# Embedding by tiles of 128 tokens, batch norm statistics from q, k and v in PSUM

### What is the reference?

```python
# embedding: for n = 2, 3, 4 a rolling hash of n tokens picks a row of a table
combined = concat([table_n[hash_n(x)] for n in (2, 3, 4)])   # [16, 256, 3*128]
h = combined @ proj_w.T + proj_b

# attention
spike(x) = floor(clip(x, 0, 4) + 0.5)
xs  = spike(layernorm(h))
qkv = xs @ Wqkv.T                                            # 3*128 channels
mu, var = qkv.mean(axis=(0, 1)), qkv.var(axis=(0, 1))        # over all 4096 tokens
qkv = (qkv - mu) * rsqrt(var + EPS) * gamma + beta
q, k, v = spike(qkv[0]), spike(qkv[1]), spike(qkv[2])        # 8 heads of 16
att = spike(q @ k.T)                                         # per batch row and head
h = h + spike(att @ v * scale) @ Wproj.T + bproj

# experts: softmax over 32, top 2, silu(x Wg + bg) * (x Wu + bu) @ Wd + bd
h = h + moe(layernorm(h))
```

### What was edited?

The first stage goes by tiles of 128 tokens (32 tiles, 3 gathers each) with a ring of four buffers of grams. The sum `xs^T xs` is gone. Instead TensorE computes q, k and v of every tile with the weights split in three bf16 parts, and VectorE takes `bn_stats` of each in PSUM. The statistics of the first 28 tiles are put together before the last tiles end. The spikes before rounding (`xi`) are made on VectorE instead of ScalarE. The values' shift is split on GpSimd, and batch 0's values are computed behind the third quarter of its scores. The numbers of `keep_clock` matmuls are set anew.

```diff
-FILL = (2, 4, 8, 7, 12)
+FILL = (6, 10, 12)
 KEEP = 1
+WARM = {0: (2, 6), 1: (2, 7)}
+GR = 4
+NEARLY = NT - 4
...
 # GpSimd
-            def gather(b, u):
-                if b >= 2:
-                    hold(pool, sem(f"grams_in{u}"), 16 * TPB * NG * (b // 2))
-                    hold(pool, sem("grams_used"), b - 1)
+            def gather(i, u):
+                if i >= GR:
+                    hold(pool, sem(f"grams_in{u}"), 16 * NG * (i // GR))
+                    hold(pool, sem("grams_used"), i - GR + 1)
                 for n in range(NG):
...
+            pool.wait_ge(sem("bn_made"), 2)
+            pool.tensor_copy(col3[:, 1, 0:1], bn_bh[:, 2:3]).then_inc(sem("pool_v"), 1)
...
 # TensorE: every tile
+            def project(i, u):
+                if live(i, NT):
+                    t = u % TPB
+                    pe.wait_ge(sem("gramsT_a"), i + 1)
+                    pe.wait_ge(sem("gramsT_b"), i + 1)
+                    after(pe, sem("h_made"), i)
+                    for n in range(NG):
+                        last = pe.matmul(bank[4][:, 0:C], gramsT[:, t, n, :], wembT[:, n, :], start=(n == 0), stop=(n == NG - 1))
                     last.then_inc(sem("projected"), 1)
...
-                    for t in range(TPB):
-                        last = pe.matmul(bank[7][:, 0:C + 1], xs[:, v, t, 0:C], xs[:, v, t, :], ...)
+                    pe.transpose(bank[6][:, 0:C // 2].bitcast(BF16), xs[:, u % 2, :], identb[:, :]).then_inc(sem("xs_turned"), 1)
+
+            def qkv(b):
+                if live(b, NT):
+                    pe.wait_ge(sem("xsT_made"), b + 1)
+                    after(pe, sem("v_statted"), b)
+                    for g, dst in enumerate([bank[7][:, 0:P], bank[7][:, P:2 * P], bank[5][:, 0:P]]):
+                        for part in range(3):
+                            last = pe.matmul(dst, wT3[:, part, g * C:(g + 1) * C], xsT[:, bass.ds(b * P, P)],
+                                             start=(part == 0), stop=(part == 2))
...
+                else:
+                    turn(i, u)
+                    project(i, u)
+                    turn_xs(i - 1, u - 1)
+                    qkv(i - 1)
...
 # ScalarE: every tile
+                    act.activation(gramsT[:, t, 2, lo:hi], bank[2 * t + 1][:, lo:hi], ACT.Copy).then_inc(sem("gramsT_b"), 1)
+                if not last:
+                    turned(i - 1)          # xsT of the tile before, from bank 6
...
+                    act.activation(sd_h[:, u % 2, :], mv_h[:, u % 2, 1:2], ACT.Sqrt, bias=eps[:, :]).then_inc(sem("sd_made"), 1)
...
 # VectorE: every tile
+                else:
+                    turned(i, u)           # copies the turned grams out of PSUM
+                    spikes(i - 1, u - 1)   # reciprocal
+                    qk_stats(i - 2)        # bn_stats of q and of k
+                    spikes_out(i - 1, u - 1)   # xi, then xs
+                    v_stats(i - 2)         # bn_stats of v
+                residual(i, u)             # h, bn_stats, bn_aggr
...
 # VectorE: after the last tile
-            dve.tensor_scalar(gn[:, :], bank[7][:, 0:C + 1], 1.0 / NTOK, None, ALU.mult).then_inc(sem("mean_made"), 1)
-            dve.tensor_copy(mrow[:, :], bank[0][0:1, 0:P]).then_inc(sem("mrow_made"), 1)
-            dve.tensor_tensor(cov[:, :], gn[:, 0:C], bank[1][:, 0:C], ALU.subtract).then_inc(sem("cov_made"), 1)
-            dve.tensor_tensor(wtc[:, :], wT[:, :], bank[2][:, 0:3 * C], ALU.mult).then_inc(sem("wtc_made"), 1)
-            dve.tensor_copy(muvar[:, :, :].rearrange("p a g -> p (a g)"), bank[3][:, 0:6]).then_inc(sem("bn_var"), 1)
+            qk_stats(NT - 1)
+            dve.bn_stats(chunk(2, NT - 1), bank[5][:, 0:P]).then_inc(sem("v_statted"), 1)
+            dve.bn_aggr(mv3[:, 0, :], fst[:, 0, :])
+            dve.bn_aggr(mv3[:, 1, :], fst[:, 1, :]).then_inc(sem("qk_var"), 1)
+            dve.bn_aggr(mv3[:, 2, :], fst[:, 2, :]).then_inc(sem("v_var"), 1)
...
 # TensorE: batch 0's values, after the third quarter of its scores
                     scores(s, u % 2, 2)
+                if isinstance(s, int) and s == 0:
+                    pe.wait_ge(sem("bv_made"), 1)
+                    values(0)
```

More of the change, by code:

```diff
@@ L177, in build @@
         nmr = sb("nmr", [P, 2, TPB], F32)
-        xi = sb("xi", [P, 2, TPB, C], I16)
-        xs = sb("xs", [P, 2, TPB, C + 1], BF16)
-        xsT = sb("xsT", [P, NTOK], BF16)
[L183 to L187, removed]
+        st_e = sb("st_e", [P, 6], F32)
+        mv_h = sb("mv_h", [P, 2, 2], F32)
+        sd_h = sb("sd_h", [P, 2, 1], F32)
+        rstd_h = sb("rstd_h", [P, 1], F32)
+        xi = sb("xi", [P, C], I16)
+        xs = sb("xs", [P, 2, C], BF16)
+        xsT = sb("xsT", [P, NTOK], BF16)
+        qst = sb("qst", [P, 3, NEARLY * 6], F32)
+        fst = sb("fst", [P, 3, 3 + 4 * 6], F32)
+        mv_e = sb("mv_e", [P, 3, 2], F32)
+        mv3 = sb("mv3", [P, 3, 2], F32)
+        gain = sb("gain", [P, 3], F32)
+        shift = sb("shift", [P, 3], F32)
         bn_sd = sb("bn_sd", [P, 3], F32)
@@ L367, in _ @@
                       allow_small_or_imprecise_dtypes=True).then_inc(sem("iotas"), 1)
-            def gather(b, u):
-                if b >= 2:
-                    hold(pool, sem(f"grams_in{u}"), 16 * TPB * NG * (b // 2))
-                    hold(pool, sem("grams_used"), b - 1)
+            def gather(i, u):
+                if i >= GR:
+                    hold(pool, sem(f"grams_in{u}"), 16 * NG * (i // GR))
+                    hold(pool, sem("grams_used"), i - GR + 1)
                 for n in range(NG):
-                    if b == 0:
+                    if i == 0:
                         hold(pool, sem("ids_made"), n + 1)
-                    for t in range(TPB):
[L379 to L384, removed]
+                    pool.indirect_dma_start(grams[:, u, n, :], None, emb[n],
+                                            bass.IndirectOffsetOnAxis(ap=ids[:, i, n:n + 1], axis=0))\
+                        .then_inc(sem(f"grams_in{u}"), 16)
+            for i in range(NT):
+                gather(i, i % GR)
+            pool.wait_ge(sem("bn_made"), 2)
+            pool.tensor_copy(col3[:, 1, 0:1], bn_bh[:, 2:3]).then_inc(sem("pool_v"), 1)
+            pool.wait_ge(sem("pool_v"), 1)
+            pool.tensor_tensor(rest_c[:, 1, 0:1], bn_bh[:, 2:3], col3[:, 1, 0:1], ALU.subtract).then_inc(sem("pool_v"), 1)
+            pool.wait_ge(sem("pool_v"), 2)
+            pool.tensor_copy(col3[:, 1, 1:2], rest_c[:, 1, 0:1]).then_inc(sem("pool_v"), 1)
+            pool.wait_ge(sem("pool_v"), 3)
+            pool.tensor_tensor(rest_c[:, 1, 1:2], rest_c[:, 1, 0:1], col3[:, 1, 1:2], ALU.subtract).then_inc(sem("pool_v"), 1)
+            pool.wait_ge(sem("pool_v"), 4)
+            pool.tensor_copy(col3[:, 1, 2:3], rest_c[:, 1, 1:2]).then_inc(sem("vb_split"), 1)
             pool.wait_ge(sem("pads_in"), 16)
@@ L452, in keep_clock, with turn @@
                     pe.matmul(bank[to][:, :], onesb[:, :], xsT[:, 0:512], start=True, stop=True)
[L455 to L460, removed]
+            def turn(i, u):
+                if live(i, NT):
+                    t = u % TPB
+                    pe.wait_ge(sem(f"grams_in{u}"), 16 * NG * (i // GR + 1) if isinstance(i, int) else 16 * NG // GR * (i - u) + 16 * NG)
+                    after(pe, sem("gramsT_a"), i - 1)
+                    after(pe, sem("gramsT_b"), i - 1)
@@ L461, in turn @@
                     for n in range(NG):
-                        for t in range(TPB):
-                            dst = bank[2 * v + n // 2][:, (n % 2) * S + t * P:(n % 2) * S + (t + 1) * P]
-                            last = pe.transpose(dst, grams[:, v, t, n, :], ident[:, :])
+                        last = pe.transpose(bank[2 * t + n // 2][:, (n % 2) * P:(n % 2) * P + P], grams[:, u, n, :], ident[:, :])
                     last.then_inc(sem("grams_used"), 1)
[L467 to L478, removed]
+            def project(i, u):
+                if live(i, NT):
+                    t = u % TPB
+                    pe.wait_ge(sem("gramsT_a"), i + 1)
[3 more added lines that the diff above has]
+                        last = pe.matmul(bank[4][:, 0:C], gramsT[:, t, n, :], wembT[:, n, :], start=(n == 0), stop=(n == NG - 1))
@@ L479, in embed, with turn_xs @@
                     last.then_inc(sem("projected"), 1)
[L480 to L483, removed]
+            def turn_xs(b, u):
+                if live(b, NT):
                     pe.wait_ge(sem("xs_made"), b + 1)
                     after(pe, sem("xsT_made"), b)
[L486 to L512, removed]
@@ new lines, in qkv @@
+            def qkv(b):
+                if live(b, NT):
+                    pe.wait_ge(sem("xsT_made"), b + 1)
[4 more added lines that the diff above has]
+                                             start=(part == 0), stop=(part == 2))
+                        if g > 0:
+                            last.then_inc(sem("k_out_e" if g == 1 else "v_out_e"), 1)
@@ new lines, in embed @@
```

(192 more changed lines are left out.)

98 lines of the change are left out of this document (24 added, 74 removed).

### What did one profiled run look like?

The page is one execution under the profiler, slowest core; times in us unless marked ns, Lnnn a source line. Parts: engine busy times, 40 slices in busy tenths (PEclk is TensorE's granted clock), DMA queues, the critical chain, the costliest instruction groups (busy, mean ns, idle before and its releaser), DMA issues. The chain is left out here.

```text
span 459.4 us, 12043 instructions
## 1 busy us (share of the span) xinstructions
PE 350.0 (76%) x2936; PEld 289.9 (63%) x2937; DVE 288.2 (63%) x1270; ACT 248.9 (54%) x613; POOL 253.8 (55%) x298
## 2 busy tenths in 40 slices
PE   2264647465759899999998655999999999999700
PEld 1153646364735456666664425999999999999600
DVE  6823232333344878999997653777777767777547
ACT  0122121212241988898995432777777777777444
POOL 5777777777700002667667770566666566666600
PEclk9977765765798999999997557999999999999955
DMA  2165455555673000111111111333322322211078
GB/s 75 54 189 187 140 172 143 169 161 147 185 193 82 1 1 8 43 50 43 41 41 49 54 53 48 86 93 86 85 79 80 81 75 82 75 44 24 2 277 273
DMA packets 49898, 43.29 MB, mean 94 GB/s; under 512 B 7606, under 2 KB 45250, under 8 KB 49870
## 3 DMA queue, kind: packets, MB, share of 16 engines
q1 hardware_dynamic: 41710, 28.13, 21.0%
q0 software_dynamic: 8160, 14.84, 10.7%
HBM read 30.15 MB, written 14.81 MB: 98 GB/s over the span
## 5 line engine op out<-in xcount | busy, mean ns | idle before, releaser
L416 POOL DMA_INDIRECT results<-row_mem,pair_i x95 | 93.3, 983 | 67.9 <-issue 52.3
L379 POOL DMA_INDIRECT grams_mem<-in_L_tok_emb,ids x96 | 90.9, 947 | 33.2 <-issue 27.7
L654 PE MATMUL bank<-row_mem,att_mem 128*128 128x128 f32 x760 | 102.2, 278 | 0.0
L654 PEld LDWEIGHTS bank<-row_mem,att_mem 128*128 128x128 f32 x760 | 94.1, 195 | 0.1
L805 ACT ACTIVATE gramsT_mem<-bank,att_mem 128x128 f32<-128x128 f32 x190 | 59.3, 364 | 48.6 <-PE bank L654 48.6
L1180 DVE SCALAR_TENSOR_TENSOR gramsT_mem<-bank,att_mem,gramsT_mem 128x128 f32<-128x128 f32 x190 | 57.9, 346 | 42.5 <-ACT gramsT_mem L805 40.2
L407 POOL DMA_INDIRECT regions<-row_mem,slot x64 | 61.9, 968 | 28.0 <-issue 16.1
L668 PE MATMUL bank<-wd,gramsT_mem 128*128 x380 | 63.6, 290 | 0.0
L813 ACT ACTIVATE att_mem<-wgu_mem 128x516 f32 x95 | 60.0, 632 | 0.5 <-issue 0.4
L464 PE MATMUL bank<-ident,grams_mem 128*128 128x128 f32 x96 | 22.2, 395 | 44.7 <-DMA grams_mem<-in_L_tok_emb,ids 44.5
L668 PEld LDWEIGHTS bank<-wd,gramsT_mem 128*128 128x128 f32 x380 | 50.1, 192 | 1.5
(11 more groups left out here) (237 smaller groups left out, 588.7 us busy)
## 6 DMA issues: line engine op xcount, KB each, us to landing
grams_mem<-regions SPq DMA_DIRECT2D x95, 66.0 KB, 1.8
wgu_mem<-in_L_ffn_Wg SPq DMA_DIRECT2D x16, 256.0 KB
wgu_mem<-in_L_ffn_Wu SPq DMA_DIRECT2D x16, 256.0 KB
wd<-in_L_ffn_Wd SPq DMA_DIRECT2D x16, 256.0 KB
wgu_mem<-results SPq DMA_DIRECT2D x8, 512.0 KB, 6.8
regions<-pad_row SPq DMA_DIRECT2D x1, 2112.0 KB, 11.7
out_h<-h_all SPq DMA_DIRECT2D x8, 256.0 KB, 5.0
grams_mem<-in_L_tok_emb,ids POOLq DMA_INDIRECT x96, 2.7
```

The source lines that it names most:

```text
L379: pool.indirect_dma_start(grams[:, u, t, n, :], None, emb[n], bass.IndirectOffsetOnAxis(ap=ids[:, b * TPB + t, n:n + 1], axis=0))\
L416: pool.indirect_dma_start(results, bass.IndirectOffsetOnAxis(ap=pair_i[:, u, :], axis=0), yy[:, u % YR, :], None, bounds_check=NPAIR - 1, ...
L654: last = pe.matmul(bank[u % 2][:, c * P:(c + 1) * P], wr[:, u % WR, c * P:(c + 1) * P], xgT[:, u % 2, :], start=True, stop=True)
```

### How fast was the old version?

| what | value |
|---|---|
| median of 3 runs | 461.34 us (460.16 to 461.36) |
| the profiled execution's own time | 461.23 us |
| its span in the profile | 459.4 us |
| busy PE / DVE / ACT / POOL | 350.0 / 288.2 / 248.9 / 253.8 us |

### Faster or slower?

Slower: a run takes 1.4% more time than it did.

| | before | after |
|---|---|---|
| time, median of 5 runs | 461.36 us (460.16 to 464.19) | 472.47 us (467.21 to 479.19) |
| span of the profiled execution | 459.4 us | 470.6 us |
| last turn of grams starts | 128.31 us | 140.77 us |
| VectorE's first piece of scores | 149.45 us | 153.15 us |
| VectorE's ninth piece (third round) | 157.31 us | 169.06 us |

The changed kernel is slower: the ratio is 1.0144, with a 95% interval of 1.0092 to 1.0196. The ratio leaves out its two longest runs (479.0 and 479.2 us), as the comparison does with runs more than 1.5% above the fastest; the medians do not. The five runs took 467.21, 467.32, 472.47, 479.03 and 479.19 us. What follows takes apart the profiled one, 472.47 us. How the loss divides in the other four is not shown: a run of 467.32 us and the one of 479.19 us had the same mean clock, 0.90.

What follows compares the result with a forecast made beforehand. The prediction took the first stage, paced by gathers at 3.74 us a tile if the engines keep up, and its closing chain as the bound: 461.3 - 9.5 + 5 = about 457 us, range 450 to 468.

Steps and rivals of the forecast that it cites:

- a shorter close of the first stage: Last turn of grams to VectorE's first score: about 11.6 us instead of 21.1, removing 9.5 us from the path.
- a late last tile: End of the first stage: the last turn of grams comes near 133.5 us instead of 128.3, adding 5 us.
- The loop of a tile: First stage, per tile: about 3.5 us at full TensorE clock, 4.6 at half, against 3.74 us for the gathers.
- the ring from one turn of grams to the next: First stage, through TensorE, VectorE and ScalarE: steps of 0.6, 1.6, 0.45, 0.35 and 0.5 us close each tile.
- The step that failed: First stage: without long TensorE idle stretches, a clock well above 0.5 to 0.7 and about 3.6 to 3.7 us a tile.
- The way to the slower side that was named: First stage: clock near 0.7, 4.1 us a tile, last turn near 147 us, about 470 us; slower had chance 0.32.

Runs made afterwards that it cites:

- run 7: Not a run label: <kept> says "In the profiled run 7 tiles", meaning seven tiles in the profiled run of the changed kernel, 472.47 us.
- the filled kernel: The changed kernel with four more matmuls, whose result nobody reads, for each tile of the first stage: 458.37 us, ratio 0.992 to the kernel before.

### Why was the prediction wrong?

It forecast 457 us, from 461.3 less 9.5 for a shorter close of the first stage plus 5 for a late last tile; measured were 472.5 us, 11.1 us slower than before.

**The main cause is TensorE's clock at half speed in a first stage, and in first attention rounds, that the change had made to depend on it.** In the profiled run 7 tiles late in the stage took 4.64 us each, at a granted clock of 0.50, while the gathers bring one every 3.74 us. With four matmuls that compute nothing added to each tile of the first stage, and nothing else, the changed kernel took 458.4 us (457.9 to 460.7) instead of 472.5 (467.2 to 479.2); the clock between 92 and 132 us rose from 0.57 to 0.99 and between 152 and 168 us from 0.57 to 1.00. The same remedy in the kernel before, six matmuls that compute nothing in each round of its first stage, raised its clock from 0.63 to 0.82 between 60 and 100 us and left its time at 462.7 against 463.1 us.

**The shorter close was right.** From the last turn to VectorE's first scores it took 12.4 us instead of 21.1; 11.6 had been forecast, so the gain was 8.8 us of the 9.5. The rest goes with the clock as well: where the last turn ran at half clock (0.87 or 0.88 us for its three matmuls) this way took 12.4 to 12.6 us in three traces, and where it ran at full clock (0.52 us) 11.4 us in two.

**The loop of a tile was right.** 3.5 us at full and 4.6 us at half clock had been forecast, and 3.49 and 4.64 us were measured, around the 3.74 us of the gathers. The steps agree too: the ring from one turn of grams to the next had been put at 0.6, 1.6, 0.45, 0.35 and 0.5 us, and in one tile at full clock they are 0.64 (turn to VectorE), 1.53 (to the turn of `xs`), 0.36 (to ScalarE), 0.42 (to q, k and v) and 0.51 us (to the next turn). That it is a loop of waits at full clock was shown by computing q, k and v one round later: the same work then took about 3.05 us for a tile, the last turn came at 131.9 instead of 140.8 us, and the kernel took 462.6 us.

**The step that failed is the clock, and with it the term "5 us late".** The prediction reasoned that TensorE, without long idle stretches, would have a clock well above the 0.5 to 0.7 of before and need 3.6 to 3.7 us a tile. By its own 3.5 and 4.6 us that leaves room for about four tiles in 30 at half speed; it was ten. For most of the stage the clock was full: by the lengths of its matmuls, TensorE ran at full speed from about 34.6 to 95.7 us. But the first three tiles ran at half speed, 4.6 us each, and at about 95.7 us the clock fell to half, in a loop whose idle stretches were under 1 us, and stayed there until about 130 us; 7 tiles took 4.64 us each, so that the last turn came at 140.8 us and not at 133.5. With the clock held, by the four added matmuls, it came at 131.2 us. So 9.6 us of the 12.5 us delay are the clock's, 2.5 of them already there at the 21st of 32 tiles. What made the clock fall at that point, with the loop unchanged, is not known. The other 2.9 us are left in the filled kernel: it had caught up with its gathers at 126.2 us, where TensorE waited for a DMA, but the last tile is turned only after the spikes of the one before, and those wait on VectorE for statistics, among them an aggregation of 0.88 us.

**A term was missing.** The first two attention rounds got no term in the forecast, which took them as unchanged. They took 15.9 us instead of 7.9. Two kernels with the same rounds at half clock (the changed one, and the one with q, k and v one round later) took 15.9 us both; with the clock at full they took 10.6, so 5.3 us go when the clock is held. The remaining 2.7 us come from what was added or moved there, extra fillers and the values of batch 0. How they divide is settled in part only. With the extra fillers taken out the first round took 4.2 us at full clock, against 4.6 with them and 3.8 in the kernel before; no traced second round without them stayed at full clock. At half clock both rounds took 12.5 us without the extra fillers and 15.9 with them, so there the fillers cost 3.4 us.

The way to the slower side that was named, a clock near 0.7, 4.1 us a tile, the last turn near 147 us and about 470 us in all, had the right mechanism: the loop and not the gathers sets the pace. That its total lies near the measured 472.5 us is partly luck: the turn came 6 us earlier than it said, and the 8.0 us lost in the rounds were not in it.

### What carries over to other kernels?

Before moving work onto TensorE inside a stage that something else paces, compute the period of the loop at both clock levels and compare each with that pace; if only the full clock fits, the gain hangs on a clock that may drop. Measure it: fillers in the waits of the loop, in the old kernel and in the new, tell in two runs whether the clock costs either of them time. And a filler placed at the head of a stage can decide the whole stage (458.4 us with it, 514 us in three of four runs without), so the spread of the runs counts as much as the median.

### What did the runs show of the hardware?

- The clock fell to half in a loop without long waits. From 64 to 92 us TensorE was busy 17.68 of 28 us at a granted clock of 1.00, with no idle stretch of 1 us. A transpose at 94.92 us still took 0.23 us; the nine matmuls of q, k and v at 95.69 us took 1.14 instead of 0.67 us, and so it stayed until about 130 us. Four more matmuls for each tile, from the start of the stage on, held the clock.
- At the start of the stage the granted clock and the lengths disagree. It reads 1.00 from 24 us on, but projections at 25.76 and 30.15 us took 1.62 and 1.65 us, the length of half clock; the first of 0.94 us is at 34.64 us.
- A busy TensorE does not by itself get its clock back. With the first stage filled and the extra fillers of the first rounds taken out, attention ran at 0.50 for more than 120 us while TensorE was busy 40.00 of 40 us from 160 to 200 us and in each of the next two 40 us; 514 us in three runs, and 457.6 us in a fourth with a mean clock of 0.93. In the changed kernel, which has these fillers, the half clock of the first rounds ended at about 167 us, so a stage that begins at half clock need not stay there.
- The Trainium skill, "TensorE: Matmul & The Clock Gate", section "What's actually happening", states that the default is the throttled state and that activity releases it. The first stage agrees, where fillers held the clock at 1.00. The attention stage without the extra fillers does not: a fully busy TensorE stayed at 0.50, and there the measurement decides. What in the instructions counts as activity no run here separates.
